# Layer 0 of a two-layer graph network: the source term of the attention score moved from the edges to the nodes, and the stores by source without a bounds check

### What does this kernel compute?

```python
feats = jnp.maximum(x @ W1h + b1h, 0.0) @ W2h + b2h
f_src, f_dst = feats[src], feats[dst]
x_cat = jnp.concatenate([f_src, f_dst, elem[:, None]], axis=1)
score = (x_cat @ awh + abh)[:, 0]
w = jnp.exp(score - jnp.max(score))
pooled = jax.ops.segment_sum(w[:, None] * f_dst, src, num_segments=n)
row_sum = jax.ops.segment_sum(w, src, num_segments=n)
return pooled / row_sum[:, None]
```

### Which lines change?

The source part of the score is no longer added for each edge. `prepare` keeps it for each node (`src_score`), `layer0_sum` takes its maximum off, floors it at -20 and exponentiates it, and `layer0_nodes` multiplies the row sum by that factor ahead of the reciprocal and the reciprocal by it behind. In `layer0_edges` the source one-hots, their matmuls, the selection and the reduction go; the destination part is copied to the row and the weight part added in place. The feature banks stay two, and one-hots are made four groups ahead instead of two. The stores drop their bounds check; a slot without an edge gets a spare row of its own, so its store is carried out. The lists of 16-bit indices in DRAM go from three to two.

```diff
-SCRAP = TRASH + P
+SCRAP = TRASH + EL * TPG * P
...
+SRC_FLOOR = -20.0
...
-                pool.iota(t.trash[:, :], pattern=[[0, 1]], base=TRASH, channel_multiplier=1,
+                pool.iota(t.trash[:, :], pattern=[[P, EL * TPG]], base=TRASH, channel_multiplier=1,
...
                         nc.scalar.activation(ftmp[:, w, :], ps_f[w % 2][:, 0:HEADS * FH], ACT.Copy).then_inc(s.f_copied, 1)
+                        nc.scalar.activation(t.src_score[:, bass.ds(c * CW + w, 1), :].rearrange("p a h -> p (a h)"),
+                                             ps_f[w % 2][:, HD:HEADS * FH:FH], ACT.Copy)
                         nc.scalar.activation(hi, ps_f[w % 2][:, 0:HEADS * FH], ACT.Copy).then_inc(s.f_hi, 1)
...
-                        sp.dma_start(wide[:, b, :, :], t.row_dram[0:2, bass.ds(e0, GE)].partition_broadcast(P)).then_inc(wide_in[b], 16)
+                        sp.dma_start(wide[:, b, :], t.row_dram[0:1, bass.ds(e0, GE)].rearrange("a e -> (a e)").partition_broadcast(P)).then_inc(wide_in[b], 16)
...
-                    nc.vector.tensor_scalar(hot[:, b, 0, :], wide[:, b, 0, :], t.lane[:, 0:1], None, ALU.is_equal)
-                    nc.vector.tensor_scalar(hot[:, b, 1, :], wide[:, b, 1, :], t.win_lane[:, bass.ds(g, 1)], None,
+                    nc.vector.tensor_scalar(hot[:, b, :], wide[:, b, :], t.win_lane[:, bass.ds(g, 1)], None,
                                             ALU.is_equal).then_inc(hot_made[b], 1)
...
-                    dve.wait_ge(s.d, n + 2)
+                    nc.vector.tensor_tensor(at_f[:, tiles], t.edge[:, tiles, 5], t.trash[:, 2 * pair * TPG:(2 * pair + 2) * TPG],
+                                            ALU.subtract).then_inc(s.d, 1)
+                    dve.wait_ge(s.d, n + 3)
                     nc.vector.tensor_scalar(t.valid[:, tiles], t.local[:, tiles], float(P), None, ALU.is_lt).then_inc(s.d, 1)
-                    dve.wait_ge(s.d, n + 3)
-
-                    nc.vector.scalar_tensor_tensor(at_f[:, tiles], t.edge[:, tiles, 5], t.trash[:, 0:1], t.valid[:, tiles],
-                                                   ALU.subtract, ALU.mult).then_inc(s.d, 1)
                     dve.wait_ge(s.d, n + 4)
+
+                    nc.vector.tensor_tensor(at_f[:, tiles], at_f[:, tiles], t.valid[:, tiles], ALU.mult).then_inc(s.d, 1)
+                    dve.wait_ge(s.d, n + 5)
                     dve.sem_inc(s.recorded, 1)
-
-                def pick(r, b, g):
-
-                    dve.wait_ge(a_ready[b], r + 1)
-                    dve.wait_ge(summed[b], r)
-                    for q in range(TPG):
-                        nc.vector.scalar_tensor_tensor(terms[:, b, q, 0:NW * HEADS], t.win_of_col[:, :],
-                                                       t.edge[:, bass.ds(g * TPG + q, 1), 3:4].rearrange("p a c -> p (a c)"),
-                                                       ps_a[b % 2][:, q, 0:NW * HEADS], ALU.is_equal, ALU.mult).then_inc(picked[b], 1)
 
                 def addresses(r, b, g):
                     dve.wait_ge(row_out[b], 16 * TPG * r)
-                    nc.vector.tensor_scalar(at[:, b, :], at_f[:, bass.ds(g * TPG, TPG)], t.trash[:, 0:1], None, ALU.add).then_inc(at_set[b], 1)
-
-                def sum_terms(r, b):
-                    dve.wait_ge(picked[b], TPG * (r + 1))
-                    dve.wait_ge(terms_in[b], 2 * (r + 1))
-                    nc.vector.tensor_reduce(row[:, b, :, D:D + HEADS], terms[:, b, :, :].rearrange("p q (w h) -> p q h w", h=HEADS),
-                                            AX.X, ALU.add).then_inc(summed[b], 1)
+                    nc.vector.tensor_tensor(at[:, b, :], at_f[:, bass.ds(g * TPG, TPG)], t.trash[:, b * TPG:(b + 1) * TPG], ALU.add).then_inc(at_set[b], 1)
+
+                def scores(r, b, g):
+
+                    tiles = bass.ds(g * TPG, TPG)
+                    dve.wait_ge(dst_kept[b], r + 1)
+                    nc.vector.tensor_tensor(row[:, b, :, D:D + HEADS], row[:, b, :, D:D + HEADS], weighted[:, tiles, :],
+                                            ALU.add).then_inc(scored[b], 1)
 
                 def keep_scores(r):
-                    dve.wait_ge(summed[EL - 1], r + 1)
+                    dve.wait_ge(scored[EL - 1], r + 1)
                     nc.vector.tensor_scalar(t.score[:, bass.ds(r * EL * TPG, EL * TPG), :],
-                                            row[:, :, :, D:D + HEADS].rearrange("p g q h -> p (g q) h"), 0.0, None, ALU.add)
+                                            row[:, :, :, D:D + HEADS].rearrange("p g q h -> p (g q) h"), 0.0, None, ALU.add).then_inc(s.turn, 1)
 
                 def body(r, last):
                     for b in range(EL):
-                        pick(r, b, EL * r + b)
-
-                        if b < EL - 2:
-                            one_hots(r, b + 2, EL * r + b + 2)
+                        if b < EL - 4:
+                            one_hots(r, b + 4, EL * r + b + 4)
                         elif not last:
-                            one_hots(r + 1, b + 2 - EL, EL * r + b + 2)
+                            one_hots(r + 1, b + 4 - EL, EL * r + b + 4)
                         addresses(r, b, EL * r + b)
                         if b % 2 == 1 and b < EL - 1:
                             records(r, b // 2 + 1)
                         elif b % 2 == 1 and not last:
                             records(r + 1, 0)
-                        sum_terms(r, b)
+                        scores(r, b, EL * r + b)
                     keep_scores(r)
 
-                one_hots(0, 0, 0)
-                one_hots(0, 1, 1)
+                for b in range(4):
+                    one_hots(0, b, b)
                 records(0, 0)
...
-                        pe.wait_ge(picked[(b - 2) % EL], TPG * (r + (b >= 2)))
-                        for q in range(TPG):
-                            for k in range(3):
-                                last = nc.tensor.matmul(ps_a[b % 2][:, q, 0:NW * HEADS], hot[:, b, 0, q * P:(q + 1) * P],
-                                                        t.table3[:, :, k * ROWW + HD:k * ROWW + HEADS * FH:FH],
-                                                        start=k == 0, stop=k == 2)
-                        last.then_inc(a_ready[b], 1)
-                        pe.wait_ge(f_copied[(b - 2) % EL], r + (b >= 2))
+                        pe.wait_ge(f_copied[(b - FB) % EL], r + (b >= FB))
                         for q in range(TPG):
                             for k in range(3):
                                 feats = t.table3[:, bass.ds(win, 1), k * ROWW:k * ROWW + HEADS * FH].rearrange("p a f -> p (a f)")
-                                last = nc.tensor.matmul(ps_f[b % 2][:, q, 0:HEADS * FH], hot[:, b, 1, q * P:(q + 1) * P], feats,
+                                last = nc.tensor.matmul(ps_f[b % FB][:, q, 0:HEADS * FH], hot[:, b, q * P:(q + 1) * P], feats,
                                                         start=k == 0, stop=k == 2)
                         last.then_inc(f_ready[b], 1)
...
-                        act.wait_ge(summed[b], r)
-                        nc.scalar.activation(terms[:, b, :, WEIGHT_TERM:WEIGHT_TERM + HEADS], weighted[:, tiles, :], ACT.Copy).then_inc(terms_in[b], 1)
                         act.wait_ge(row_out[b], 16 * TPG * r)
                         nc.scalar.activation(row[:, b, :, D + HEADS], t.edge[:, tiles, 2], ACT.Copy)
+                        act.wait_ge(s.turn, r)
                         act.wait_ge(f_ready[b], r + 1)
-                        nc.scalar.activation(terms[:, b, :, DST_TERM:DST_TERM + HEADS], ps_f[b % 2][:, :, HD + 1:HEADS * FH:FH],
-                                             ACT.Copy).then_inc(terms_in[b], 1)
+                        nc.scalar.activation(row[:, b, :, D:D + HEADS], ps_f[b % FB][:, :, HD + 1:HEADS * FH:FH],
+                                             ACT.Copy).then_inc(dst_kept[b], 1)
                         for q in range(TPG):
                             last = nc.scalar.activation(row[:, b, q, 0:D].rearrange("p (h f) -> p h f", h=HEADS),
-                                                        ps_f[b % 2][:, q, 0:HEADS * FH].rearrange("p (h f) -> p h f", h=HEADS)[:, :, 0:HD],
+                                                        ps_f[b % FB][:, q, 0:HEADS * FH].rearrange("p (h f) -> p h f", h=HEADS)[:, :, 0:HD],
                                                         ACT.Copy)
                         last.then_inc(f_copied[b], 1)
                 rounds(act, NG // EL, turn)
@@ -671,12 +650,11 @@
                     for b in range(EL):
                         pool.wait_ge(f_copied[b], r + 1)
                         pool.wait_ge(at_set[b], r + 1)
-                        pool.wait_ge(summed[b], r + 1)
-                        pool.sem_inc(s.turn, 1)
+                        pool.wait_ge(scored[b], r + 1)
+                        pool.sem_inc(s.send_turn, 1)
                         for q in range(TPG):
```

(70 more changed lines are left out.)

6 lines of the change are left out of this document (3 added, 3 removed).

### Where does the old version spend its time?

How to read it: one execution, slowest core, us unless ns; L and a number is a source line. 1 busy time by engine, 2 the same in 40 slices (tenths; PEclk the granted TensorE clock), 3 DMA queues, 4 the chain that set the end, 5 groups by cost and what they waited for, 6 DMA issues and landing times. The chain is left out here.

```text
span 2347.1 us, 56323 instructions
## 1 busy us (share of the span) xinstructions
PE 1717.8 (73%) x8406; PEld 1101.3 (47%) x8407; DVE 1701.3 (72%) x5446; ACT 1264.4 (54%) x7207; POOL 1472.0 (63%) x2042
## 2 busy tenths in 40 slices
PE   7579798888888629996867777767674056666685
PEld 5456565555555426664324444444443034444452
DVE  1994487777777649998536777777776568888757
ACT  3223343333333329994336777787775068778610
POOL 2111477777777759994007777777773078888682
PEclk8778887666676669998985555565555589999955
DMA  3034366555565339993249999998994056666601
GB/s 98 6 108 150 85 170 168 155 155 153 148 150 147 94 115 270 271 268 107 90 136 256 261 264 264 265 259 266 261 254 123 1 164 179 175 178 179 134 12 43
DMA packets 405941, 386.33 MB, mean 165 GB/s; under 512 B 104368, under 2 KB 364974, under 8 KB 405766
## 3 DMA queue, kind: packets, MB, share of 16 engines
q1 hardware_dynamic: 346054, 216.70, 35.6%
q0 software_dynamic: 59840, 169.14, 22.4%
HBM read 271.70 MB, written 120.64 MB: 167 GB/s over the span
## 5 line engine op out<-in xcount | busy, mean ns | idle before, releaser
L677 POOL DMA_INDIRECT rows_by_src<-layer_edges_row,layer_edges_at x440 | 432.7, 983 | 145.7 <-issue 142.8
L1181 ACT ACTIVATE layer_scores_prod<-layer_scores_prod 128x64 f32<-128x64 f32 x1760 | 422.8, 241 | 137.2 <-DVE layer_scores_prod L1151 133.9
L1106 PE MATMUL layer_scores_ps_q<-all_table,layer_scores_hot 128*128 x1320 | 309.8, 404 | 175.3 <-DVE layer_scores_hot_r L1134 174.3
L1092 POOL DMA_INDIRECT layer_scores_key<-keys,layer_scores_at x220 | 208.8, 949 | 205.8 <-DVE layer_scores_at L1138 139.1
L1181 ACT ACTIVATION_READ_ACCUMULATOR layer_scores_prod<-layer_scores_prod (+1 forms) x1760 | 327.9, 186 | 0.0
L634 PE MATMUL layer_edges_ps_a<-all_table,layer_edges_hot 128*128 128x100 bf16 x1320 | 275.2, 358 | 64.9 <-DVE layer_edges_hot L549 62.3
L1453 PE MATMUL layer_sum_ps<-layer_sum_rhs,layer_sum_hot 128*128 128x261 f32 x880 | 228.9, 401 | 122.3 <-POOL layer_sum_rhs L1376 89.2
L1106 PEld LDWEIGHTS layer_scores_ps_q<-all_table,layer_scores_hot 128*128 128x128 bf16 x1320 | 163.0, 125 | 252.7 <-issue 203.6
L642 PE MATMUL layer_edges_ps_f<-all_table,layer_edges_hot 128*128 x1320 | 265.1, 356 | 9.9 <-ACT layer_edges_row L662 9.5
L767 PE MATMUL layer_sum_ps<-layer_sum_rhs,layer_sum_hot 128*128 128x260 f32 x880 | 220.5, 409 | 56.5 <-POOL layer_sum_rhs L735 56.5
L1092 POOL DMA_INDIRECT layer_scores_both<-keys_and_values,layer_scores_at x220 | 208.7, 949 | 67.1 <-issue 66.8
(11 more groups left out here) (281 smaller groups left out, 3295.0 us busy)
## 6 DMA issues: line engine op xcount, KB each, us to landing
layer_sum_rin<-rows_by_src SPq DMA_DIRECT2D x220, 264.0 KB, 3.2
values_by_slot<-layer_scores_both SPq DMA_DIRECT2D x110, 260.0 KB
layer_sum_vin<-values_by_slot SPq DMA_DIRECT2D x110, 260.0 KB
layer_edges_wide<-edge_rows SPq DMA_DIRECT2D x220, 128.0 KB, 3.7
layer_scores_wide<-edge_rows SPq DMA_DIRECT2D x220, 128.0 KB
rows_by_src<-prepare_neutral SPq DMA_DIRECT2D x50, 264.0 KB
rows_by_src<-layer_edges_row,layer_edges_at POOLq DMA_INDIRECT x440
all_edge<-edge_records SPq DMA_DIRECT2D x220, 8.0 KB
```

The lines of the kernel that those rows point to most:

```text
L677: pool.indirect_dma_start(t.rows_dram, bass.IndirectOffsetOnAxis(ap=at[:, b, q:q + 1], axis=0), row[:, b, q, :], None, bounds_check=NROWS - 1,
L1092: pool.indirect_dma_start(gathered(b, q), None, t.key_dram if b % 2 == 0 else t.both_dram, bass.IndirectOffsetOnAxis(ap=at[:, b, q:q + 1], ...
L1106: nc.tensor.matmul(ps_q[b % BANKS][:, q, :], hot[:, b, q * P:(q + 1) * P], t.table3[:, bass.ds(win, 1), k * ROWW:k * ROWW + D].rearrange(" ...
L1181: last = nc.scalar.activation(terms, terms, ACT.Copy, accum_out=t.score[:, bass.ds(g * TPG + q, 1), h])
```

### What were the times without the change?

| | before |
|---|---|
| median of three runs | 2353.7 us |
| profiled execution, span | 2347.1 us |
| TensorE matmul busy | 1717.8 us (73%) |
| VectorE busy | 1701.3 us (72%) |
| GpSimd busy | 1472.0 us (63%) |
| ScalarE busy | 1264.4 us (54%) |
| DMA moved | 386.33 MB |

### What did the forecast say?

GpSimd's issue of scattered stores was taken to set the pace where the change acts; 2353.7 - 9 (cheaper stores) - 2 (earlier first store) + 4 (additions) gave about 2347 us, range 2325 to 2361.

### What happened to the run time?

About level: a run takes 0.31% more time than it did.

| | before | changed |
|---|---|---|
| median of 20 runs | 2354.54 us | 2362.53 us |
| lowest to highest | 2346.34 to 2366.06 us | 2353.66 to 2368.41 us |
| profiled execution, span | 2347.1 us | 2361.4 us |
| TensorE matmul busy | 1717.8 us | 1547.7 us |
| VectorE busy | 1701.3 us | 1510.2 us |

The ratio is 1.0031, with a 95% interval of 1.0019 to 1.0042: the changed kernel is about 7 us slower (7.3 by the ratio; differences between kernels are given by their ratios from here on). TensorE has lost 170 us of work and VectorE 191 us, and GpSimd 6 us.

A forecast was written before the change was run, and what follows sets the result against it.

The forecast's parts named there:

- That GpSimd sets the pace: Edge stage: GpSimd's 440 scattered stores of 983 ns fill 401.8 us of 400, so a faster TensorE gains nothing.
- The 2.52 us a group: TensorE from 400 to 800 us: (197.4 + 195.3) / 156 = 2.52 us a group, close behind GpSimd's 2.58.
- The price of a store: GpSimd's edge-stage stores: dropping the bounds check saves 0 to 34 ns each, 0 to 15 us over 440, taken as 9.
- The first store: Start of the edge stage: first store about 2 us earlier, since its chain loses a matmul and a selection.
- The additions: Preparation's 25 ScalarE copies, node stage's ten VectorE products with waits, second maximum: estimated 5 us, part hidden, counted as 4.
- The copies in the preparation: 25 small ScalarE copies in the preparation, counted within the 5 us of additions at 0.2 us a small instruction.
- The strongest way to the other side: Whole kernel: a store still costs 983 ns without its check, all additions lie on the path, time 2360 us.

### Why was the prediction wrong?

**The main cause.** The forecast added up 9 us less for cheaper stores, 2 us less for an earlier first store and 4 us more for the additions. The two gains in the edge stage did not come, and a cost of the diff was missing from the sum. With the edge stage changed alone (source matmuls and bounds check gone, no work per node), and one-hots made two groups ahead as in the old kernel, the kernel took 1.4 us less than the old one (ratio 0.9994, interval 0.9979 to 1.0009: at most 5.0 us), where 11 had been forecast. Making one-hots four groups ahead, which the sum does not hold, added 3.9 us. The work per node added 4.8 us, near the 4 that were counted. Together that is the 7.3 us by which the changed kernel came out slower (ratio 1.0031, interval 1.0019 to 1.0042), where 7 us less had been forecast.

The two costs come from four kernels with this lighter edge stage, each measured beside the old one (the 0.9994 on another chip than the 1.0011 and the 1.0015):

| ratio to the old kernel | two groups ahead | four groups ahead |
|---|---|---|
| without the work per node | 0.9994 | 1.0011 |
| with it | 1.0015 | 1.0031 |

Four ahead costs 0.0017 and 0.0016, the work per node 0.0021 and 0.0020, each the same with the other as without it. Each mean is uncertain by about 0.0014, 3.4 us (an estimate from the intervals of the four ratios), so both costs are clear of noise, though not by much. That the three parts add up to the whole follows from how they are taken; that each cost is the same in both pairs is what the runs add.

**That GpSimd sets the pace: right.** The prediction held that taking the source matmuls away would bring nothing by itself. From 400 to 800 us GpSimd was full in both profiles (401.8 and 400.2 us of 400 with the pauses ahead of its stores), while ScalarE's wait for earlier stores grew from 174.4 to 268.8 us. That is where the 170 us of TensorE work went that were removed: into waiting. The 2.52 us a group that the prediction read for TensorE counts time twice in which matmuls of two lines overlap: TensorE was busy for 349.8 of those 400 us in the old kernel, 2.24 us for each group of 256 edges, so it was further from setting the pace than it seemed.

**The price of a store: right in kind, too large.** It was set between 0 and 34 ns by the gathers of 949 and 979 ns that have no check, and taken as 9 us in all. With only the check put back the changed kernel's median store went from 969 to 979 ns and the stretch of the stores from 559.8 to 564.3 us: 4.5 us. In all, the stretch shrank by 6.5 us (566.3 to 559.8). Of the other 2 us, 0.8 is a pause behind the second store that is gone, and the rest is spread over the stage, where fewer stores took over 1 us. With the stores alone changed the old kernel's median store was 969 ns too, so the lighter engines beside it had no part in that price; they had one in the single long stores, since the mean was 976 ns there and 970 in the changed kernel. The time did not move with the stores alone (ratio 1.0001, interval 0.9988 to 1.0015).

**The first store: wrong in sign, by 5 us.** It was forecast 2 us earlier, because a matmul and a selection leave its chain. It came 3.1 us later (12.6 instead of 9.5 us after the first load). The step that failed: the prediction counted what the diff takes out of the chain and not what it puts in, the waits for loads. The diff made one-hots four groups ahead, and VectorE waited for four loads, 1.6 to 2.1 us apart, before it made the addresses of the first store: they began 9.45 us after the first load instead of 5.88. With two groups ahead the first store came 8.7 us after the first load, 0.8 us earlier than in the old kernel (so the chain did get shorter), and the time fell by 0.0016 of the old kernel's, 3.8 us (4.0 us in the pair without the work per node). The stores' stretch was the same 559.6 us, so the depth brought nothing in exchange.

**The additions: about the right size, by another reckoning.** They were estimated at 5 us and counted as 4, at 0.2 us an instruction. Leaving them out of the changed kernel took 4.7 us off, and 4.9 us with one-hots two ahead; putting them alone into the old kernel added 8.5 us (5.2 to 12.0). The traces show where, and it is not the count of instructions, so that the sum came near is luck in part. Two products in a turn lengthen the chain by 0.61 us in the first two turns (0.76 to 1.37 us) and by about 0.75 us in the other three (0.97 to 0.99 before, 1.72 to 1.74 after), because they also end the overlap of the reciprocal with the instruction behind it: 2 x 0.61 + 3 x 0.75 = 3.5 us. The factor puts 1 us between the sum and the node stage (4.7 to 5.7 us). Beyond that the node stage goes with the granted clock: over the later turns it was 0.90 in all four profiled kernels with the products and 0.93 to 1.00 in the four without, and the stretch from the first to the last row product was 92.0 to 92.5 us with them and 85.5 to 89.2 us without. That the products cause the lower clock is what eight profiles suggest; no run tested it by itself.

**The copies in the preparation: no cost shown.** The prediction counted them among the additions. The changed kernel's profile shows the preparation's end 6 us later, and the copies were the obvious suspect. But one kernel with the copies took 17.8 us there, like the old one, and one without them 23.8 us. Over eight profiles it was 17.8, 20.2, 23.8 and 24.1 us with the copies and 17.7, 17.8, 17.8 and 23.8 without. The matmuls' work is the same, and the granted clock falls to half at another moment of it. The copies are neither needed for the late end nor enough for it; that they make it likelier is not excluded. The Trainium skill, page "TensorE: Matmul & The Clock Gate", section "What's actually happening", says that the window of the clock gate runs freely and does not start over with the kernel; the traces agree in that the same work meets the fall at different places from one profile to another (between 240 and 244 us of the span in the changed kernel, after 248 us in the old one).

**The strongest way to the other side** that was named (the store keeps its price, all additions count, 2360 us) came within 3 us of the measured 2362.5 us partly by luck: the store did get cheaper, and the late first store that made up for it was not in that account.

**What stays open.** Why the light edge stage brings so little. In the profile of the edge stage alone the stretch from the first store to the last is 5.4 us shorter than in the old kernel (560.9 against 566.3) and the first store 0.8 us earlier, 6.2 us together, more than the 5.0 that the time allows at most; with the stores alone changed the stretch was 3.5 us shorter and the time the same. So part of what is gained among the stores is lost elsewhere, as far as single profiles tell, and no run shows where. The last stage is one suspect: it is 3.2 us longer in four of the five profiled kernels with the light edge stage and in none of the three with the old one. The granted clock in the preparation, worth up to 6 us, is another. One profile a kernel cannot settle it: the untouched stages between the node stage and the last took 1045.7 to 1056.5 us in the eight profiles, a spread larger than the change under study. By the same token the stretches of the two profiles, which add up to 0.1 us for what the diff touches (-6.5 for the stores, +3.1 for their start, -0.5 and +1.0 ahead of and behind the sum, +3.0 for the node stage), do not speak against the 7.3 us of the 20 runs a side.

### What carries over to other kernels?

Where an engine's issue sets the pace of a stage, count a change there by that engine's instruction alone, and count everything moved out of the stage at full price, because where it lands it may stand in a chain. A product moved from thousands of edges to a few nodes is cheap in work and still costs its latency, each wait and each lost overlap, in every turn of a serial chain. When a diff deepens a prefetch, look at what the same engine has to do behind it, in program order, at the first turn: it now waits for that many more loads before its first useful result. And when a change has several parts, time them in pairs, with and without each other: here that told apart costs of 4 and 5 us that single profiles could not.

### What did the runs show of the hardware beside that?

VectorE can be held for nearly the whole of a GpSimd instruction. In the untouched last stage the changed kernel lost 3.2 us so, in two blocks; one of them (start us, duration us; the five VectorE instructions are one row):

```profile
2293.18 5.38 DVE L1653 SCALAR_TENSOR_TENSOR layer_nodes_v<-layer_nodes_v,layer_nodes_rstd,layer_nodes_shifted 128x256 f32<-128x256 f32 x5
...
2294.43 3.06 POOL L1611 TENSOR_TENSOR layer_nodes_shifted<-all_x,layer_nodes_beta 128x1280 f32 x1
```

and the same block in the kernel before, where GpSimd's long instruction starts 0.3 us before the block ends:

```profile
2281.66 3.94 DVE L1661 SCALAR_TENSOR_TENSOR layer_nodes_v<-layer_nodes_v,layer_nodes_rstd,layer_nodes_shifted 128x256 f32<-128x256 f32 x5
...
2285.28 3.07 POOL L1619 TENSOR_TENSOR layer_nodes_shifted<-all_x,layer_nodes_beta 128x1280 f32 x1
```

One of the five instructions in the changed kernel took 3.1 us, from 2294.67 to 2297.77 us, with GpSimd's instruction from 2294.43 to 2297.49 beside it; the other four took 0.47 to 0.94 us. In the kernel before, VectorE's next instructions, of another kind (BATCH_NORM_STATS2), ran beside the same GpSimd instruction in 0.41 to 0.43 us each. Which of the two comes first goes with TensorE's granted clock earlier in that stage: it rose to 0.97 or 0.98 for a stretch of 8 us in the changed kernel and in three kernels made of it, and 0.50 throughout in the kernel before and the three others, one of which had the light edge stage and one the work per node. The Trainium skill, page "GPSIMD Engine Reference", section "8. Key points", states that GpSimd shares its interfaces to SBUF with VectorE and that VectorE instructions with two SBUF inputs contend for them; these instructions have two, and the trace agrees.
